# Another order of the same instructions on every engine of a fused attention and feed-forward kernel

**Profile.** How to read it: one execution, slowest core, us unless ns; L and a number is a source line. 1 busy time by engine, 2 the same in 40 slices (tenths; PEclk the granted TensorE clock), 3 DMA queues, 4 the chain that set the end, 5 groups by cost and what they waited for, 6 DMA issues and landing times.

```text
span 294.6 us, 4532 instructions; the slowest of 8 cores (292.9 to 294.6 us)
## 1 busy us (share of the span) xinstructions
PE 272.1 (92%) x1595; PEld 236.2 (80%) x1595; DVE 270.2 (92%) x433; ACT 201.9 (69%) x299; POOL 52.4 (18%) x97
## 2 busy tenths in 40 slices
PE   7689999997999799979997999799999999899991
PEld 5678887786888688868886888687899999799891
DVE  5798998989998999899989998999899999999794
ACT  1486989694899489947995779675748663515560
POOL 3272210220022002200220022001203010402022
PEclk9999999999999999999999999999999999999999
DMA  5672211202020112011111110110000000000011
GB/s 148 164 137 54 71 38 37 71 0 53 21 66 8 46 27 65 11 37 34 38 35 36 37 27 12 36 36 3 0 2 0 2 1 2 0 0 2 0 39 36
DMA packets 16935, 10.53 MB, mean 36 GB/s; under 512 B 4624, under 2 KB 16400, under 8 KB 16912
## 3 DMA queue, kind: packets, MB, share of 16 engines
q1 hardware_dynamic: 16640, 10.24, 13.9%
q10 hardware_dynamic: 272, 0.00, 0.1%
HBM read 6.56 MB, written 0.52 MB: 24 GB/s over the span
## 4 chain that ended last, share of the span: by engine, by line
PE 31%; DVE 30%; issue 16%; ACT 15%; DMA 4%; POOL 1%; SPq 1%; DVEq 0%; POOLq 0%; ACTq 0%
PE ps_out L1137 9%; PE ps_s L1113 8%; DVE sum_a L699 6%; DVE p_lo L688 5%; ACT p_hi L505 4%; DVE acc_y L751 4%; ACT p L504 4%; PE ps_aux L1162 4%; PE ps_s L1234 3%; PE ps_aux L1087 3%; DMA wq_raw<-in_L_attn_Wq_dram 2%; DVE sum_b L900 2%; ACT q_sq L469 2%; DVE q_turns L666 1%; DMA qT<-q_turns 1%
## 5 line engine op out<-in xcount | busy, mean ns | idle before, releaser
L688 DVE TENSOR_TENSOR p_lo<-p,p_hi 128x1024 fp32r<-128x1024 f32 x60 | 72.8, 1214 | 8.9 <-ACT p_hi L505 8.9
L504 ACT ACTIVATE p<-ps_s 128x1024 f32<-128x1024 f32 x60 | 61.8, 1030 | 25.2 <-PE ps_s L1113 25.0
L505 ACT ACTIVATE p_hi<-ps_s 128x1024 fp32r<-128x1024 f32 x60 | 61.7, 1029 | 0.0
L1113 PE MATMUL ps_s<-qT_lo,kT_hi 128*128 128x512 f32 (+1 forms) x152 | 54.8, 360 | 0.4 <-ACT p_hi L505 0.4
L1113 PE MATMUL ps_s<-qT_hi,kT_lo 128*128 128x512 f32 (+1 forms) x152 | 54.4, 358 | 0.0
L1113 PE MATMUL ps_s<-qT_hi,kT_hi 128*128 128x512 f32 (+1 forms) x152 | 54.3, 358 | 0.0
L1137 PE MATMUL ps_out<-p_hi,v_lo 128*128 128x512 f32 (+1 forms) x136 | 50.8, 374 | 0.0
L1137 PE MATMUL ps_out<-p_lo,v_hi 128*128 128x512 f32 (+1 forms) x136 | 50.1, 369 | 0.0
L1137 PE MATMUL ps_out<-p_hi,v_hi 128*128 128x512 f32 (+1 forms) x136 | 49.9, 367 | 0.0
L388 POOL CAST p_sum_hl<-p_sum 128x32 fp32r<-128x32 f32 x19 | 9.0, 474 | 154.4 <-DVE p_sum L705 154.4
L1113 PEld LDWEIGHTS ps_s<-qT_lo,kT_hi 128*128 128x128 f32 x152 | 28.7, 189 | 5.7 <-issue 0.8
(11 more groups left out here) (180 smaller groups left out, 581.3 us busy)
## 6 DMA issues: line engine op xcount, KB each, us to landing
qT<-q_turns SPq DMA_DIRECT2D x48, 64.0 KB, 2.1
wq_raw<-in_L_attn_Wq_dram SPq DMA_DIRECT2D x8, 256.0 KB, 4.3
wo_raw<-in_L_attn_Wout_dram SPq DMA_DIRECT2D x8, 256.0 KB, 3.0
x_own<-in_L_attn_x_dram SPq DMA_DIRECT2D x2, 256.0 KB, 3.3
x_other<-in_L_attn_x_dram SPq DMA_DIRECT2D x2, 256.0 KB, 5.4
out_dram<-y SPq DMA_DIRECT2D x4, 128.0 KB, 1.8
wkv_raw<-in_L_attn_Wkv_dram SPq DMA_DIRECT2D x1, 256.0 KB, 7.2
wi_gate<-in_L_ffn_w_gate_dram SPq DMA_DIRECT2D x1, 256.0 KB, 5.8
```

Of the source, the lines that this page charges most:

```text
L504: act.activation(p32[n % NB][:, :], ps_s[n % 2][:, :], ACT.Exp, scale=SCALE)
L505: act.activation(p_hi[n % NB][:, :], ps_s[n % 2][:, :], ACT.Exp, scale=SCALE).then_inc(p_done, 1)
L688: nc.vector.tensor_tensor(p_lo[n % NB][:, :], p32[n % NB][:, :], p_hi[n % NB][:, :], ALU.subtract).then_inc(p_lo_done, 1)
L1113: ins = pe.matmul(ps_s[n % 2][:, j * (W // per):(j + 1) * (W // per)], kT[a][:, (j0 + j) * P:(j0 + j + 1) * P], qT[k % 2][w][:, hd, q], st ...
```

**Starting point.**

- time, median of 3: 296.22 us (295.44 to 296.32)
- profiled execution, its own time: 296.45 us
- its span, slowest core: 294.6 us (cores 292.9 to 294.6)
- PE busy: 272.1 us, 92%
- DVE busy: 270.2 us, 92%
- ACT busy: 201.9 us, 69%
- POOL busy: 52.4 us, 18%
- DMA, mean: 36 GB/s
- granted TensorE clock, this core: 0.998

**Computes.**

```python
# x: (4, 1024, 256); 16 heads of 128; one key/value head; all fp32 (weights of the second part int8)
xn = layernorm(x) * g_norm
q = xn @ Wq                      # 16 heads
k, v = split(xn @ Wkv)           # one head for all
q = 4 * l2norm(16 * q per head); k = 4 * l2norm(k)
attn = softmax(q @ k.T)          # per head
out = concat(attn @ v) @ Wout
x = layernorm(x + layernorm(out) * g_out)
gate = silu((x @ w_gate) * s_gate); up = (x @ w_up) * s_up      # 256 -> 1024
x = layernorm(x + ((gate * up) @ w_down) * s_down)              # 1024 -> 256
```

**Modification.** The lists of all four compute engines are written out in another order, from the first loads to the last norm; some helpers are cut in pieces (statistics and moments, the three steps of a denominator, square and copy of a query projection), and each wait is moved into the operation that needs it. The work, the tiles and the buffers stay the same. In the middle rounds, PE now has `second` of two units back to back and up to four units behind `scores`. The second warm-up batch moves behind the second transpose of x; the second half's x2 transpose moves ahead of `gate_up(7)`; the dummy activation for Silu moves to just before the first Silu. The core of the diff, on PE:

```diff
-            for k in range(PAIRS - 2):
-                for s in range(STEPS):
-                    n = STEPS * k + s
-                    if s == AT_Q:
...
-                        q_project(k + 1, ps_aux)
-                    scores(n + AHEAD)
-                    if s == AT_DEN and k >= 1:
-                        pe.wait_ge(q_copied, k + 2)
-                        pair_denominators(k - 1)
-                    if s in AT_Y and k >= 1:
-                        e = 2 * (k - 1) + AT_Y.index(s)
-                        pe.wait_ge(y_added, e)
-                        project(e)
...
-                    second(n)
...
+            for k in range(1, 4):
+                n = STEPS * k
+                e = 2 * k
+                scores(n + 5)
+                project(e - 2)
+                scores(n + 6)
+                second(n + 2)
+                second(n + 3)
+                project(e - 1)
+                scores(n + 7)
+                second(n + 4)
+                scores(n + 8)
+                second(n + 5)
+                scores(n + 9)
+                q_project(k + 2)
+                second(n + 6)
+                scores(n + 10)
+                second(n + 7)
+                scores(n + 11)
+                pair_denominators(k)
+                second(n + 8)
+                second(n + 9)
+                scores(n + 12)
...
+            gate_up(5)
+            down(0)
+            gate_up(6)
+            down(1)
+            x2_transpose(1)
+            down(2)
+            gate_up(7)
```

On DVE the sums and the low parts also change places, for instance in one middle round:

```diff
+            p_split(16)
+            p_split(17)
+            sum_first_units(4)
+            q_norm_sum(3)
+            p_split(18)
+            pair_mask(1)
+            sum_unit(4, 2)
+            wo_split(2)
+            pair_sum(1)
+            out_split(3)
+            pair_inverse(1)
+            sum_unit(4, 3)
+            p_split(19)
+            q_turn(3, 0)
+            sum_fold(4)
+            y_add(2)
```

More of the change, by code:

```diff
@@ L585, in hidden_hi, with gate_silu @@
                 act.activation(h[0][:, o, g * HQ:(g + 1) * HQ], h32[u % NF][:, :], ACT.Copy).then_inc(h_hi, 1)
[L587 to L592, removed]
+            def gate_silu(u):
+                if u == 0:
+                    act.activation(silu_out[:, :], half_neg[:, 0:1], ACT.Silu)
                 act.wait_ge(gu_mm, u + 1)
@@ new lines, in _ @@
+            wq_split(1)
+            v_evac(1)
+            k_square(1)
+            kt_evac(0)
+            qt_evac(0, 1)
+            wo_split(0)
+            k_square(2)
+            v_evac(2)
+            exps(0)
+            kt_evac(1)
+            exps(1)
+            wo_split(1)
+            wq_split(2)
+            q_square(1)
+            exps(2)
+            q_copy(1)
+            exps(3)
+            q_scale(1, 0)
+            exps(4)
+            exps(5)
+            q_scale(1, 1)
+            qt_moved_evac(1, 0)
@@ new lines, in _ @@
+            exps(6)
+            out_split(0)
+            exps(7)
+            exps(8)
+            qt_moved_evac(1, 1)
+            exps(9)
+            q_square(2)
+            q_copy(2)
+            exps(10)
+            out_split(1)
+            wq_split(3)
+            for k in range(1, 3):
+                n = STEPS * k
+                e = 2 * k
+                exps(n + 3)
+                q_scale(k + 1, 0)
+                exps(n + 4)
+                exps(n + 5)
+                q_scale(k + 1, 1)
+                qt_moved_evac(k + 1, 0)
+                exps(n + 6)
+                out_split(e)
+                wo_split(k + 1)
+                wq_split(k + 3)
+                exps(n + 7)
+                exps(n + 8)
+                qt_moved_evac(k + 1, 1)
+                cast(2 * k - 2)
+                if k == 1:
+                    cast(1)
+                exps(n + 9)
+                if k == 2:
+                    cast(3)
+                q_square(k + 2)
+                q_copy(k + 2)
+                exps(n + 10)
+                out_split(e + 1)
@@ new lines, in _ @@
+            exps(27)
+            q_scale(4, 0)
+            exps(28)
+            exps(29)
+            exps(30)
+            qt_moved_evac(4, 0)
+            out_split(6)
+            q_scale(4, 1)
+            exps(31)
+            exps(32)
+            wq_split(6)
+            exps(33)
+            q_square(5)
+            q_copy(5)
+            wo_split(4)
+            qt_moved_evac(4, 1)
+            exps(34)
+            exps(35)
+            q_scale(5, 0)
+            out_split(7)
+            q_scale(5, 1)
@@ new lines, in _ @@
+            exps(36)
+            cast(4)
+            exps(37)
+            qt_moved_evac(5, 0)
+            exps(38)
+            out_split(8)
+            qt_moved_evac(5, 1)
+            cast(5)
+            exps(39)
+            wo_split(5)
+            wq_split(7)
+            exps(40)
+            exps(41)
+            q_copy(6)
+            q_square(6)
+            exps(42)
+            out_split(9)
+            exps(43)
+            exps(44)
+            q_scale(6, 0)
+            exps(45)
@@ new lines, in _ @@
+            q_scale(6, 1)
+            qt_moved_evac(6, 0)
+            exps(46)
+            out_split(10)
+            exps(47)
+            qt_moved_evac(6, 1)
+            exps(48)
+            exps(49)
+            exps(50)
+            out_split(11)
+            q_square(7)
+            q_copy(7)
+            exps(51)
+            wo_split(6)
+            exps(52)
+            exps(53)
+            qt_evac(7, 0)
+            out_split(12)
+            qt_evac(7, 1)
+            exps(54)
+            out_split(13)
@@ new lines, in _ @@
+            exps(55)
+            wo_split(7)
+            exps(56)
+            exps(57)
+            exps(58)
+            out_split(14)
+            exps(59)
+            exps(60)
+            exps(61)
+            out_split(15)
+            out_split(16)
+            exps(62)
+            exps(63)
+            out_split(17)
+            out_split(18)
+            x2_evac(0)
+            gate_silu(0)
+            gate_silu(1)
+            hidden_hi(0)
+            hidden_hi(1)
+            gate_silu(2)
@@ new lines, in _ @@
+            gate_silu(3)
+            gate_silu(4)
+            gate_silu(5)
+            hidden_hi(2)
+            x2_evac(1)
+            hidden_hi(3)
+            gate_silu(6)
+            hidden_hi(4)
+            hidden_hi(5)
+            gate_silu(7)
+            hidden_hi(6)
+            hidden_hi(7)
+            gate_silu(8)
+            hidden_hi(8)
+            gate_silu(9)
+            hidden_hi(9)
+            gate_silu(10)
+            gate_silu(11)
+            gate_silu(12)
+            hidden_hi(10)
@@ L600, in _, with x_moments @@
+            hidden_hi(11)
+            hidden_hi(12)
+            gate_silu(13)
+            gate_silu(14)
+            hidden_hi(13)
+            hidden_hi(14)
+            gate_silu(15)
         @block.vector
         def _(dve):
-            def x_norm(g):
+            def x_moments(g):
+                dve.wait_ge(x_stats, g + 1)
+                for t in range(g * PT, (g + 1) * PT):
+                    ins = nc.vector.bn_aggr(mv[:, t, :], stats[:, t, :])
+                ins.then_inc(x_mv, 1)
@@ L1046, in _ @@
-            for t in range(PT, HT):
-                y_scale(t)
-                y_residual(t)
-                y_moments(t)
-            for t in range(PT, HT):
-                y_norm(t)
+            warm_ones()
+            picks()
+            x_stat(0)
+            x_moments(0)
+            x_stat(1)
+            x_moments(1)
+            x_apply(0)
+            x_apply(1)
+            wq_split(0)
+            x_split(0)
+            x_stat(2)
+            x_split(1)
+            x_moments(2)
@@ new lines, in _ @@
+            wkv_split()
+            x_stat(3)
+            x_apply(2)
+            x_moments(3)
+            q_norm_sum(0, 0)
+            q_norm_sum(0, 1)
+            x_apply(3)
+            x_split(2)
+            q_norm(0, 0)
+            k_norm_sum(0)
+            x_split(3)
+            q_norm(0, 1)
+            k_norm(0)
+            v_split(0)
+            k_norm_sum(1)
+            qt_split(0, 0)
+            kt_split(0)
+            qt_split(0, 1)
+            k_norm_sum(2)
+            k_norm(1)
@@ new lines, in _ @@
+            same_rows()
+            v_split(1)
+            k_norm(2)
+            wo_split(0)
+            v_join()
+            kt_split(1)
+            p_split(0)
+            sum_first_units(0)
+            wo_split(1)
+            p_split(1)
+            q_norm_sum(1)
+            sum_unit(0, 2)
+            p_split(2)
+            wq_split(2)
+            p_split(3)
+            q_turn(1, 0)
+            sum_unit(0, 3)
+            p_split(4)
+            sum_fold(0)
+            p_split(5)
@@ new lines, in _ @@
+            p_split(51)
+            den_inverse(11)
+            q_norm(7)
+            y_add(11)
+            p_split(52)
+            sum_unit(12, 3)
+            p_split(53)
```

(226 more changed lines are left out.)

842 lines of the change are left out of this document (409 added, 433 removed).

**Effect.** The edit saved 2.5% of the run time.

The changed kernel takes 289.45 us against 296.27 us in the same measurements; the ratio is 0.9745 (95% interval 0.9705 to 0.9784), which is 7.6 us less, with 6.4 to 8.7 us by the interval.

What follows compares the result with a forecast made beforehand. The prediction took PE and DVE together to bound the head loop, with a round not much below 28.7 us. Six rounds at 0.7 us less gave 296.2 - 4.2 = 292.0 us, range 288.0 to 296.8 us.

Steps and rivals of the forecast that it cites:

- What sets the time: Head loop: PE and DVE bind together; about 1.3 us of a 29.91 us round is waiting, much before output projections.
- The size of the round: Head loop: PE's work is 28.6 us a round; 0.7 us gained in each of six rounds, 4.2 us in all.
- VectorE as a floor: Head loop: DVE's own work of 28.4 us means a round cannot fall much below 28.7 us.
- The lead of the scores: Head loop: second products trail scores by up to four units instead of two, so late low parts no longer stop PE.
- The rival named in the forecast: Head loop: trailing second products hold back exponentials and scores, 0.5 us more per round, 299.2 us; chance of slower 0.20.
- The start: First 10 us: PE is busy for only 6.63 us, hangs on the loads, and stays as it is.
- The end: Last heads and feed-forward part: order changed too, with small gains and losses that cancel.

**Why the prediction was right in direction and range, and too small in size.**

- **What sets the time.** The forecast said that PE and VectorE bind the head loop together and wait for one another, mostly PE before the second output projection of a round for the addition of the first. That was so, and it is the main cause of the gain: PE lost 1.83 us per round there (1.65 us of it shown as idle), and in the new order none. A round fell from 29.9 to 28.0 us, the last query projection came at 198.0 in place of 204.2 us on one core, with one more unit of scores (1.4 us) done ahead of it. That is 7.5 of the 9.5 us which that core's span lost: 0.7 up to the second query projection, then 1.1 lost again up to the third, 6.6 gained in the four rounds that follow and 1.3 from there to the last. With the stall put back into the new order, and the lead of the scores kept, PE idled 8.8 us in three waits and the kernel took 300.03 us.

- **The size of the round.** The forecast counted PE's work in a round as 28.6 us, took 28.7 us as the floor and expected 0.7 us gained in each of six rounds, 4.2 us. This term was mis-sized. The 1.68 us of an output projection, read from the chain of waits, is that of one behind the stall, counted to the end of its last product; on the same core the next work starts after 1.52 us, and the projection without a stall takes 1.37 us (1.41 in the new order). So PE's work is 28.0 us and the stall 1.83 us, not 1.3 us, and only five of the six rounds have it. Measured gain per round: 1.9 us in two rounds, 1.4 us in two others.

- **VectorE as a floor.** The forecast held that a round can't fall much below 28.7 us, as VectorE's work of 28.4 us is nearly as long as PE's. PE's round fell to 28.0 us while VectorE took 29.3 us for one round of its list, 28.0 without its waits for ScalarE. The round held 28.0 us only because VectorE could run behind: its additions started 1.7, 3.0 and 4.2 us after the projections they belong to in three successive rounds. Its dependent small steps are also spread out in the new order, but a run that did this on top of two moved operations was 2.4 us slower than with those two alone.

- **The lead of the scores.** The forecast said the second products trail by up to four units so that a late low part no longer stops PE. That was not what stopped PE in the kernel before: its waits in the loop were for the addition, and none of note for low parts of the exponentials (at the old lead with that stall out, 0.7 us in four waits). A longer lead alone, on PE, gave 330.30 us, as ScalarE stood 59.3 us in 13 waits, up to 7.3 us each, before the eviction of a head's output. The rival named in the forecast was that trailing second products hold back exponentials and cost 0.5 us per round. The changed kernel shows no such loss; with PE's list alone moved it was some 5 us per round, by way of that eviction.

- **Is one moved operation enough?** Not in these runs. With the old lead kept and the second projection two units later the round was 29.19 us, the kernel 296.71 us, and PE waited 0.97 us for query weights instead. With two operations moved on VectorE it was 29.33 us and 293.53 us. With the later projection and the query weights earlier on VectorE it was 29.33 us and 296.00 us. With the scaling and transposing of the next queries one step later besides, the round was 30.58 us and the kernel 302.34 us, 2.5 us of each round one wait for the transposed queries. About 1.2 of the 1.9 us per round appeared only with all lists in the new order; how much of that is the longer lead, and how much ScalarE's order, was not separated.

- **The start.** The forecast said that it stays. Where the clock held it did (first scores at 22.7 in place of 22.9 us on one core); on other cores it got worse: with the second warm-up batch behind both transposes of x, four of eight cores had a granted clock of 0.83 to 0.91 between 10 and 20 us in the profiled run (one of eight, at 0.94, before). The slowest core's first scores came at 24.9 us (23.2 us on the same core before). The idle time ahead of its first query projection, 2.26 us, doesn't explain this by itself: in the kernel before one core idled 2.2 us at that place, with the batch between the transposes, and its clock held. With that batch back between the transposes the kernel took 286.25 and 286.52 us in two executions, about 2 us less again, and all eight cores kept a clock of 1.00 there.

- **The end.** The forecast let gains and losses cancel behind the loop. One core gained 2.0 us there, from the last query projection to the end. The feed-forward part's order alone changed nothing (297.55 against 296.68 us, ratio 1.0021, interval 0.9997 to 1.0046), so these 2.0 us most likely come from the last heads or from how they hand over; that was not tried further.

**What to carry to other kernels.**

When two engines each need almost a whole round, look for the operation on one that frees a buffer for the other, and measure from the end of the product to the start of its eviction, not only the idle time: here 2.9 us of queue stood between them. Moving one or two operations here uncovered the next wait each time, and only the lists of all engines moved together gave the whole gain; so after each move, check again the chains of small steps that feed the busy engines. Take an instruction's cost from a place without a stall ahead of it, and after reordering a start look at the granted clock of every core, as the slowest core sets the time.

**What the runs showed of the hardware.**

**GpSimd beside a busy VectorE.** An addition of 128x8 on GpSimd took 0.20 us in the kernel before, where VectorE was idle, and with two operations moved on VectorE 1.11 us beside a low part of 128x1024 with two SBUF inputs; the power after it 1.64 and 2.50 us. The Trainium skill, SBUF — State Buffer, section "SBUF: two separate sides", says that VectorE and GpSimd take turns on a shared port pair, held for a whole instruction, also against a VectorE operation with two SBUF inputs. The trace agrees: the slow addition starts at 116.73 us, 0.16 us into a low part of 1.21 us, and ends at 117.84 us, just behind its end at 117.78. In the whole kernel after, on one core, GpSimd's busy time rose from 52.4 to 65.4 us for the same 97 operations.

**The clock of TensorE.** On the slowest core of the kernel after, whose PE idled 1.07, 0.29 and 2.26 us in the first 11 us:

```profile
11.07 0.36 PE L1452 MATMUL ps_s<-wq_lo,xnT_hi 128*128 128x256 f32 x1 [2.26 <-DVE xnT_lo L797]
...
13.63 0.41 PE L1452 MATMUL ps_s<-wq_hi,xnT_lo 128*128 128x256 f32 x1
13.85 0.41 PE L1452 MATMUL ps_s<-wq_hi,xnT_hi 128*128 128x256 f32 x1
...
14.91 0.28 PE L1452 MATMUL ps_s<-wq_hi,xnT_lo 128*128 128x256 f32 x1
15.03 0.28 PE L1452 MATMUL ps_s<-wq_hi,xnT_hi 128*128 128x256 f32 x1
```

Between about 11.5 and 14.7 us products of 256 columns start 0.21 us apart, later 0.12 us: the lower level of 1.2 GHz and the upper of 2.4 GHz. The Trainium skill, TensorE: Matmul & The Clock Gate, section "Part 1: The HAM clock gate", gives 107 ns per 128 columns at the lower level, which is an estimate of 0.213 us for 256; the trace agrees. Idle times of PE of 3.66 us (second projection moved later) and 4.92 us (stall put back into the new order) in the loop were each followed by the lower level as well (granted clock 0.50 from 194 to 197 us behind the first, 0.72 from 100 to 112 us around the second), so such a wait costs more than its length. Behind idle times of 1.65 and 2.33 us there it stayed at 1.00.

**Dependent steps on VectorE.** From the start of the mask, the first of a denominator's three small steps, to the next operation it was 0.39 us where that one needed the mask's result and 0.20 us where it didn't. The Trainium skill, VectorE: DVE Perf Modes, section "The DRAIN you can't avoid", reports that a semaphore between chained copies costs nothing extra. For these short operations, where the next one needs the result, the rows say 0.19 us more, and the measurement decides. Spreading the steps out gained no time for the kernel here.
